# Softmax sums of 14 of 16 half-pairs: inverted after small transfers within SBUF instead of VectorE transposes

### What does this kernel compute?

```python
scores = jnp.einsum('bhqd,bhkd->bhqk', q, k)
scores = jnp.clip(scores, -80.0, 80.0)
scores = jnp.where(causal[None, None], scores, -jnp.inf)
weights = jax.nn.softmax(scores / jnp.sqrt(jnp.float32(d_qk)), axis=-1)
attn = jnp.einsum('bhqk,bhkd->bhqd', weights, v)
```

### Which lines change?

For the sums of all pairs but the last, ScalarE copies the matmul's result from PSUM into `zT`. SyncE then moves one row per head, 512 sums, into 64 partitions of 8 (`zc`); VectorE inverts `zc`; SyncE moves it back to one row per head (`zr`) and from there to 64 partitions each (`rzb`). `normalise` waits for that and stands in slots 2 and 8 instead of 1 and 6. TensorE waits for ScalarE's copy where it waited for the first transpose. The last pair keeps the transposes.

```diff
+            def inverse_sums(z, first):
+                zs = zT[:].rearrange("p a b -> p (a b)")
+                sp.wait_ge(z_copied, z + 1)
+                for h in range(2):
+                    sp.dma_start(zc[h * DL:(h + 1) * DL, :], zs[h * DL:h * DL + 1, :]).then_inc(z_gathered, 16)
+                sp.wait_ge(z_inverted, z + 1)
+                if not first:
+                    sp.wait_ge(rz_spread, 32 * z)
+                for h in range(2):
+                    sp.dma_start(zr[h * DL:h * DL + 1, :], zc[h * DL:(h + 1) * DL, :]).then_inc(rz_rows, 16)
+                sp.wait_ge(rz_rows, 32 * z + 32)
+                if not first:
+                    sp.wait_ge(o_done, z)
+                for h in range(2):
+                    sp.dma_start(rzb[h * DL:(h + 1) * DL, :, :].rearrange("p a b -> p (a b)"),
+                                 zr[h * DL:h * DL + 1, :].unsqueeze(1).to_broadcast([1, DL, HALF])).then_inc(rz_spread, 16)
+            inverse_sums(0, True)
+            with sp.Fori(0, 2 * NP - 3) as i:
+                inverse_sums(i + 1, False)
...
-                        pe.wait_ge(zT_ready, 2 * p - 1)
+                        pe.wait_ge(z_copied, 2 * p - 1)
...
-                        pe.wait_ge(zT_ready, 2 * p)
+                        pe.wait_ge(z_copied, 2 * p)
...
+                def copy_sums(z, out, first):
+                    sc.wait_ge(z_done, z + 1)
+                    if not first:
+                        sc.wait_ge(z_gathered, 32 * z)
+                    nc.scalar.copy(zT[:].rearrange("p a b -> p (a b)"), out).then_inc(z_copied, 1)
...
+                    if s == 4 and not first:
+                        copy_sums(2 * p - 1, sums_ps[1], False)
+                    if s == 8 and more:
+                        copy_sums(2 * p, sums_ps[0], first)
...
+                def invert_gathered(z):
+                    ve.wait_ge(z_gathered, 32 * z + 32)
+                    nc.vector.reciprocal(zc[:], zc[:]).then_inc(z_inverted, 1)
...
-                    if s == 4 and not first:
-                        turn(2 * p - 1, sums_ps[1])
-                    if s == 9:
-                        turn(2 * p, sums_ps[0])
+                    if s == 9 and not more:
+                        turn(0, sums_ps[0])
...
-                    if s == 1 and not first:
+                    if s == 2 and not first:
                         normalise(p - 1, 2 * p - 2, 0)
-                    if s == 4 and not first:
-                        invert(2 * p - 1)
-                    if s == 9:
-                        invert(2 * p)
-                    if s == 5 and not first:
-                        turn_back(2 * p - 1)
-                    if s == 10:
-                        turn_back(2 * p)
                     if s == 6 and not first:
+                        invert_gathered(2 * p - 1)
+                    if s == 10 and more:
+                        invert_gathered(2 * p)
+                    if s == 8 and not first:
                         normalise(p - 1, 2 * p - 1, 1)
```

More of the change, by code:

```diff
@@ L177, in build @@
         rzT = sb("rzT", [P, HALF // BT])
+        zc = sb("zc", [P, HALF // DL])
+        zr = sb("zr", [P, HALF])
         ps = [ctx.enter_context(nc.psum_tensor(f"ps{i}", [P, 2, 512], F32)) for i in range(4)]
@@ L241, in build @@
         z_done, zT_ready, rzT_ready, rzb_ready = sem("z_done"), sem("zT_ready"), sem("rzT_ready"), sem("rzb_ready")
+        z_copied, z_gathered, z_inverted = sem("z_copied"), sem("z_gathered"), sem("z_inverted")
+        rz_rows, rz_spread = sem("rz_rows"), sem("rz_spread")
         proj_o, x_attn = sem("proj_o"), sem("x_attn")
@@ L1173, in add @@
                         nc.vector.tensor_tensor(a, a, v, ALU.add).then_inc(add_done, 1)
+                def invert_gathered(z):
+                    ve.wait_ge(z_gathered, 32 * z + 32)
+                    nc.vector.reciprocal(zc[:], zc[:]).then_inc(z_inverted, 1)
                 def turn(z, out):
-                    ve.wait_ge(z_done, z + 1)
+                    ve.wait_ge(z_done, 2 * NP - 1 + z)
                     nc.vector.transpose(zT[:].rearrange("p a b -> p (a b)"), out).then_inc(zT_ready, 1)
@@ L1190, in normalise @@
                     ve.wait_ge(o_taken, z + 1)
-                    ve.wait_ge(rzb_ready, z + 1)
+                    if type(z) is int and z >= 2 * NP - 2:
+                        ve.wait_ge(rzb_ready, z + 3 - 2 * NP)
+                    else:
+                        ve.wait_ge(rz_spread, 32 * z + 32)
                     o = oT[:, bass.ds(p, 1), qt * HALF:(qt + 1) * HALF].rearrange("p a w -> p (a w)")
@@ L1238, in slot @@
                         add(p - 1, NS - 1)
-                    if s == 1 and not first:
+                    if s == 2 and not first:
                         normalise(p - 1, 2 * p - 2, 0)
-                    if s == 4 and not first:
-                        invert(2 * p - 1)
-                    if s == 9:
-                        invert(2 * p)
-                    if s == 5 and not first:
-                        turn_back(2 * p - 1)
-                    if s == 10:
-                        turn_back(2 * p)
                     if s == 6 and not first:
+                        invert_gathered(2 * p - 1)
+                    if s == 10 and more:
+                        invert_gathered(2 * p)
+                    if s == 8 and not first:
                         normalise(p - 1, 2 * p - 1, 1)
+                    if s == 9 and not more:
+                        invert(0)
+                    if s == 10 and not more:
+                        turn_back(0)
                 pairs(ve, slot)
@@ L1254, in attention @@
                 add(NP - 1, NS - 1)
-                turn(2 * NP - 1, last_sums_ps)
-                invert(2 * NP - 1)
-                turn_back(2 * NP - 1)
+                turn(1, last_sums_ps)
+                invert(1)
+                turn_back(1)
                 normalise(NP - 1, 2 * NP - 1, 1)
```

### What does the profiler show before the change?

One profiled execution on the slowest core, in us unless ns is written; L12 is line 12 of the kernel. 1 busy time (PEld: TensorE's weight loads), 2 busy tenths in 40 slices (PEclk: granted clock), 3 DMA queues, 4 the chain that ended last, 5 costly groups with the idle time before them and its releaser, 6 DMA issues.

```text
span 507.6 us, 8697 instructions
## 1 busy us (share of the span) xinstructions
PE 485.6 (96%) x2740; PEld 367.7 (72%) x2740; DVE 450.6 (89%) x964; ACT 242.9 (48%) x388; POOL 86.2 (17%) x80
## 2 busy tenths in 40 slices
PE   7999999998789999999999999999999999999995
PEld 6879898997566565555556555646588979999985
DVE  6689989989889989999999999999765889989886
ACT  3374444444766555545565655544301364444441
POOL 1233425390110000000000000000000033525310
PEclk9999999999999999999999999999999999999999
DMA  7932111000000000000000000000220001111002
GB/s 250 421 118 64 41 41 41 0 2 1 1 0 2 1 0 2 1 0 0 0 0 0 0 0 0 0 0 3 83 63 21 2 27 57 41 41 41 0 1 85
DMA packets 8521, 18.43 MB, mean 36 GB/s; under 512 B 1072, under 2 KB 2096, under 8 KB 8368
## 3 DMA queue, kind: packets, MB, share of 16 engines
q1 hardware_dynamic: 7776, 17.04, 9.9%
q10 hardware_dynamic: 720, 1.07, 0.6%
HBM read 17.06 MB, written 1.05 MB: 36 GB/s over the span
## 4 chain that ended last, share of the span: by engine, by line
PE 57%; DVE 29%; issue 9%; ACT 3%; DVEq 2%; DMA 1%; ACTq 0%
PE ps L249 15%; PE ps L250 14%; PE ps L251 14%; PE ps L675 6%; DVE psum_acc L1173 5%; PE ps L564 4%; DVE q_lo L1138 3%; DVE x L1018 3%; DVE qu L1132 3%; DVE pr L1152 2%; PE ps L572 2%; DVE pr L1148 2%; PE ps L541 1%; DVE psum_acc L1170 1%; PE ps L450 1%
## 5 line engine op out<-in xcount | busy, mean ns | idle before, releaser
L808 ACT ACTIVATE pr<-ps 128x1024 f32<-128x1024 f32 (+1 forms) x96 | 77.1, 812 | 94.4 <-PE ps L251 93.8
L1018 DVE SCALAR_TENSOR_TENSOR x<-ps,g_now,x 128x256 f32<-128x256 f32 x256 | 106.0, 476 | 14.9 <-PE ps L251 14.7
L335 POOL TENSOR_TENSOR w_hi<-w_raw,ones 128x512 fp32r<-128x512 f32 x28 | 29.7, 1061 | 341.7 <-DVE g L1003 265.6
L249 PE MATMUL ps<-w_hi,m_hi 128*128 128x256 f32 x288 | 82.3, 286 | 3.5 <-DVE m_lo L958 3.3
L250 PE MATMUL ps<-w_lo,m_hi 128*128 128x256 f32 x288 | 81.4, 283 | 0.0
L251 PE MATMUL ps<-w_hi,m_lo 128*128 128x256 f32 x288 | 81.3, 282 | 0.0
L564 PE MATMUL ps<-pr,vv 128*64 128x512 f32 (+3 forms) x384 | 73.8, 500 | 3.8 <-DVE pr L1152 2.6
L730 ACT ACTIVATE mm<-ps 128x512 f32<-128x512 f32 x72 | 43.1, 598 | 63.0 <-PE ps L251 59.2
L958 DVE TENSOR_TENSOR m_lo<-mm,m_hi 128x512 fp32r<-128x512 f32 x72 | 65.2, 906 | 6.1 <-ACT m_hi L736 5.3
L736 ACT CAST m_hi<-mm 128x512 fp32r<-128x512 f32 x72 | 44.7, 621 | 54.2 <-PE ps L251 53.9
L249 PE MATMUL ps<-q_hi,kk_hi 128*128 128x512 f32 (+2 forms) x160 | 64.3, 402 | 1.9 <-DVE q_lo L1138 1.2
(11 more groups left out here) (120 smaller groups left out, 745.3 us busy)
## 6 DMA issues: line engine op xcount, KB each, us to landing
w_raw<-in_ffn SPq DMA_DIRECT2D x34, 256.0 KB, 2.6
wo<-in_wo SPq DMA_DIRECT2D x1, 2048.0 KB, 13.4
out<-x SPq DMA_DIRECT2D x8, 128.0 KB, 1.8
x<-in_x ACTq DMA_DIRECT2D x2, 256.0 KB, 4.4
x<-in_x SPq DMA_DIRECT2D x2, 256.0 KB, 4.2
w_raw<-in_ffn ACTq DMA_DIRECT2D x2, 256.0 KB, 3.8
uq<-in_uq SPq DMA_DIRECT2D x1, 512.0 KB, 5.4
uk<-in_uk SPq DMA_DIRECT2D x1, 512.0 KB, 6.2
```

The lines of the kernel that those rows point to most:

```text
L249: nc.tensor.matmul(o, ah, bh, start=start, stop=False, skip_group_check=True)
L335: nc.gpsimd.tensor_tensor(w_hi[:, slot, :], w_raw[:, slot, :], ones[:, 0:1].to_broadcast([P, EW]), ALU.mult).then_inc(w_cut[f], 1)
L808: nc.scalar.activation(pr[:, s % NPB, :, 0:w], scores_of(s), ACT.Exp, scale=SCALE).then_inc(exp_done, 1)
L1018: nc.vector.scalar_tensor_tensor(out=x[:, t, :], in0=unit_out(m, b), scalar=0.5 if j is None else g_now[:, t, j:j + 1], in1=x[:, t, :], op ...
```

### What were the times without the change?

| | |
|---|---|
| time, median of 3 runs | 509.73 us |
| the profiled execution: time, span | 509.62 us, 507.6 us |
| busy: TensorE, VectorE, ScalarE | 485.6, 450.6, 242.9 us |
| share of the chain that ended last: TensorE, VectorE | 57%, 29% |
| shortest median landing of a transfer (128 KB, result to memory) | 1.8 us |

### What was predicted before the run?

VectorE bounds the attention, 27.15 of 27.60 us per pair; relieved to 24.2 beside TensorE's 25, a pair takes about 26.1. 1.5 us off each of seven pairs, some 10.5 us, gives 499.5 us, range 490.5 to 509.

### Faster or slower?

Run time went up by 15.8%.

The changed kernel takes 589.79 us (median of 4 runs) beside 509.74 us for the kernel before in the same comparison: 1.158 times as long, 95% interval 1.154 to 1.162, or 80.05 us more. The forecast was 499.5 us.

A forecast was written before the change was run, and what follows sets the result against it.

The forecast's parts named there:

- the price of the transfers: Chain from sums to normalisation: a copy of 0.6 us, then three transfers at 1.8 us each and a reciprocal.
- a window of 8.0 us: Second half of a pair: sums copied from 241.60, normalisation at 251.35 less about 1.7 us; chain fits with little to spare.
- TensorE's need: Attention, per pair of heads: about 25 us, estimated from matmul spacing, making TensorE the next limit, and close.
- the whole relief of VectorE: Attention: transposes and reciprocals leave VectorE, 3.3 us per pair; expected gain 1.5 us off each of seven pairs.
- VectorE did set the pace: Attention, one pair of heads: VectorE busy 27.15 of 27.60 us, falling to about 24.2 us after the change.
- ScalarE's copies: Attention: two copies per pair, about 0.6 us each, fit into ScalarE's 12 us of free time.
- The danger: Inversion and normalisation: transfers land after 3.5 us, VectorE stands over 4 us per pair, about 514 us; slower, chance 0.17.
- the second half of the queries: Normalisation in slot 8: sums ready at 238.95, copied behind ScalarE's exponential ending at 241.60; 8.0 us for the chain.

### Why was the prediction wrong?

The forecast was a gain of 10 us (its own sum gives 10.5); the kernel lost 80.05 us.

**What set the outcome.** The change puts three transfers in a row between the sums and the normalisation. The last of them reads the reciprocals of a head, 2 KB in one partition of SBUF, 64 times over to fill 64 partitions. It lands 6.3 to 9.1 us after its issue: of the two in a round, one per head, the first after 6.3 to 6.4 us and the second after 8.8 to 9.1 us. VectorE stands 97.2 us in front of 14 normalisations for it; before, it stood 0.1 us there. When only its source was spread over 64 partitions, it landed after 2.3 us and the kernel took 510.55 instead of 589.79 us; when the transfer was left out, the kernel took 505.00 us. With half the bytes in as many packets it landed after 4.0 us; with the repeated row in device memory after 2.8 us. So what is slow is neither the number of packets, nor the destination, nor the repetition, but to draw 128 KB out of one place in SBUF. With four neighbouring source partitions the kernel took 593.91 us, with four that lie four partitions apart 558.83 us (one run each): neighbours share the way out.

The Trainium skill, "SBUF — State Buffer", section "Door 1: The DMA port swizzle", says that a transfer's rate goes by how many of 16 ports its partitions reach, that partitions 0 to 3 lie on one port and 4 to 7 on another, and that one port was measured at 27.6 GB/s. The runs agree as far as the first transfer of a round goes: from that rate I estimate 128 KB / 27.6 GB/s = 4.75 us, and with the 1.7 us that the 2 KB transfer back took this makes 6.4 us, where the first landing was 6.3 us. The 8.8 to 9.1 us of the second do not come out of this estimate.

**The step that failed first: the price of the transfers.** The forecast gave each of the three transfers 1.8 us, the landing of a 128 KB store that leaves from all 128 partitions, and found 6.2 us for the chain in a window of 8.0 us. The two small transfers did land after 2.0 and 1.7 us in the median, and VectorE waited only 1.1 us in all for the first of them. The third has the same bytes as the store but leaves from one partition, and took up to 9.1 us. The price was taken by bytes where the layout of the source set it. The forecast also put the issue at nothing: the two transfers of a step go out one behind the other, and the chain has 0.51 us of issue ahead of the second each time.

**The second step that failed: TensorE's need.** The forecast put TensorE at about 25 us per pair of heads, from the spacing of matmuls in a row, and the pair at 26.1 us. With the source spread over 64 partitions, and also without the transfer, a pair took 26.8 us with the chain on TensorE from end to end. A part of the difference is in the rows of the chain: the first score matmul behind a group of value or sum matmuls takes longer (0.43 us) than those that follow (0.23 us). From the run with the spread source:

```profile
237.58 1.23 PE ps L590 x8
238.81 0.86 PE ps L598 x4
239.67 0.43 PE ps L253
240.10 0.23 PE ps L254
240.33 0.24 PE ps L255
```

So the whole relief of VectorE is worth 27.6 - 26.8 = 0.8 us per pair, some 5.6 us for seven pairs instead of the 10.5 forecast. The run without the transfer gained about 4 us (505.00 beside 509.08).

**What was right.** VectorE did set the pace, though by little: without its transposes and without the long transfer a pair went from 27.60 to 26.80 us. In the changed kernel it is busy for 24.79 us of a pair (forecast 24.2, before 27.15). ScalarE's copies fit into its free time: in the run without the last transfer, which has them all, the pairs are at TensorE's pace. The danger was named, transfers that land late, but undersized: 3.5 us each and 514 us, on the view that VectorE would stand still for over 4 us per pair. It stood 97.2 / 7 = 13.9 us per pair. The forecast looked at the second half of the queries alone, and the first half came late too: it had four slots between its inversion (slot 10) and its normalisation (slot 2 of the next pair), but only 6.2 us of VectorE's work in them (252.66 to 258.90 in the chain and timeline of a middle pair), where the way through the transfers took 12.1 us.

**Why a fast transfer alone still gains nothing.** With the source spread over 64 partitions, the middle pairs take 26.8 us, yet the kernel takes as long as before. Its matmuls for the sums, first and last start, beside those of the kernel without the transfer:

```profile
L598 PE MATMUL ps<-psum_acc,ones x64: 592/592/643, 168.7 to 370.2; 128*64 128x512 f32 x64
```

```profile
L592 PE MATMUL ps<-psum_acc,ones x64: 592/592/643, 168.7 to 365.5; 128*64 128x512 f32 x64
```

The middle pairs are equal; the 4.7 us lie in the last pair, where TensorE and VectorE have less to do and the wait for the chain of transfers lies open, and where the granted clock was 0.93 of full in the first of the two and 1.00 in the second.

Besides, in both these sums begin at 168.7 us, and at 166.4 us in the profile before. In that profile TensorE was granted its full clock in the first 20 us and from 135 to 150 us; in the profiles of these two kernels, and of the changed one, 0.91 and 0.89, ahead of everything that the change touches. The change alone does not set this: the kernel that draws the repeated row from device memory differs from the changed kernel in that source alone, and there the clock was 1.00 in both stretches and the sums begin as before:

```profile
L598 PE MATMUL ps<-psum_acc,ones x64: 592/592/643, 166.4 to 370.1; 128*64 128x512 f32 x64
```

So by these profiles some 2 us of the difference go with the clock of an execution and not with the kernel. The ten runs with the spread source lie between 507.88 us, at a mean granted clock of 0.995, and 512.82 us, at 0.986. Why the clock fell in some executions and not in others stays open.

**What TensorE's lower clock cost.** In the changed kernel TensorE was granted 0.85 of its clock over a middle pair. It had no matmul under way from 242.9 to 248.2 us, behind the wait for a long transfer; from 247.67 to 254.49 us the granted clock was 0.50, the lower of its two levels (1.2 instead of 2.4 GHz), and in the stretch of the next long transfer 1.00. Without the long transfer the same pair ran at 1.00. TensorE is hardly on the chain here: from 170 to 450 us the long transfer has 44.8% of it, and no line of matmuls more than 1.9%. So the lower clock goes with the loss and does not explain it.

### What carries over to other kernels?

Price a transfer by where its source lies, not by its bytes alone: here a row that is repeated out of one partition of SBUF went through one narrow way, and four neighbouring partitions were no wider. Before taking work off the busiest engine, find how near the next one is in that very stretch, since the gain ends there. A chain of transfers that is hidden behind work in the middle of a loop must also be hidden in its last turn, where the work beside it is less.

### What did the runs show of the hardware that was not expected?

The two long transfers of a round leave from partitions 0 and 64, and at full size they don't add up. In the window of the second one in the changed kernel the transfer engines are busy for 0.65 of the time and move 30 GB/s in all:

```profile
255.66:264.51 8.85, 8.85 (x44) 5.47 (x45) 3.20 (x9) 3.96 (x6) 0.00 (x0) 1.00 0.65 30
```

From the first issue at 255.11 to the end at 264.51 are 9.4 us for 256 KB, or 28 GB/s. With 64 KB each they landed 3.8 to 4.2 us after their issue, the later one 4.7 us after the first issue; so 128 KB more took 4.7 us more, which is 28 GB/s again. By the 27.6 GB/s of the Trainium skill, "SBUF — State Buffer", section "Door 1: The DMA port swizzle", my estimate for one such transfer alone is 64 KB / 27.6 GB/s + 1.7 us = 4.1 us; by that the two of 64 KB hardly held each other up. How two such transfers share the way, and why it differs with their size, stays open.

Transfers within SBUF mostly took SyncE's queue 0.55 us to issue, 2 KB and 128 KB alike, and 0.59 us where each long transfer was cut into four. But one that was sent while the long transfers were still under way could take far longer: in the changed kernel the first small transfer of a round, 2 KB, took up to 4.3 us to issue, and landed after up to 7.6 us. From the view of the tile `zc` (issue in ns, landing of both small transfers):

```profile
L317 SPq DMA_DIRECT2D zc<-zT x28: 463/597/4308, 171.9 to 423.9; - x28
...
DMA to landing us min/median/max: 1.6/1.8/7.6
```

Cutting a long transfer into four brought nothing while the pieces left from neighbouring partitions (593.91 us), and brought something where they left from partitions four apart (558.83 us).
